# Layer 3 attention and the feed-forwards: plain mask and maximum for the fourth score group, bias and split work in other places

## The diff under test

In a feed-forward, VectorE no longer adds the output bias to x in one piece at the start: GpSimd does so in four pieces, after the normalisation and its weight splits. The two splits of half 1's norm move from before the activation splits to behind blocks 2 and 4, and the `ahead` splits to before the last addition. In the attentions the fourth group is handled as the others up to the maximum (mask on VectorE, shift on GpSimd, plain maximum on VectorE); GpSimd adds the negated maximum, and does so after the next round's first shift. The product of the value bias with the output weights leaves the start of the stage for step 4, its operands' copies for round 0 and what uses it for round 2; the additions of the bias to pairs of sequences come one pair later, and the first scores are issued ahead of the first value product.

```diff
@@ -449,9 +449,9 @@
 
-    def dve_split(self, dve, half):
+    def dve_split(self, dve, half, chunks=range(KC)):
         env = self.env
-        for c in range(KC):
+        for c in chunks:
             n = KC * self.halves.index(half) + c
@@ -1761,6 +1761,10 @@
                     .then_inc(w_lo_done, 1)
+            pool.wait_ge(norm.normed, 4)
+            for b in range(0, B, 2):
+                pool.tensor_tensor(env.x[:, b:b + 2, :], env.x[:, b:b + 2, :],
+                                   b2[:, :].unsqueeze(1).to_broadcast([P, 2, D]), ALU.add).then_inc(b2_added, 1)
             if ahead:
@@ -1812,9 +1816,8 @@
         def _(dve):
-            norm.dve_all(dve)
-            dve.tensor_tensor(env.x[:, :, :], env.x[:, :, :],
-                              b2[:, :].unsqueeze(1).to_broadcast([P, B, D]), ALU.add).then_inc(b2_added, 1)
+            norm.dve_stats(dve, 1)
+            norm.dve_normalise(dve, 1)
             for j in range(NJ):
@@ -1822,8 +1825,12 @@
                                   f32_view(act_hi[:, half, f, :]), ALU.subtract).then_inc(lo_done, 1)
-            dve.wait_ge(b2_added, 1)
+                if j in (AHEAD, AHEAD + 2):
+                    norm.dve_split(dve, 1, [(j - AHEAD) // 2])
             for b in range(B):
+                if ahead and b == B - 1:
+                    ahead.dve_split(dve, 0)
+                dve.wait_ge(b2_added, b // 2 + 1)
                 dve.wait_ge(out_up, b + 1)
@@ -1831,8 +1838,6 @@
                     ahead.dve_normalise(dve, 0)
-            if ahead:
-                ahead.dve_split(dve, 0)
 
@@ -1999,7 +2004,7 @@
     NM, NK = 8, 2
-    SCORE_STEP, FUSED = 1, 3
+    SCORE_STEP, BY_POOL, BIAS_STEP = 1, 3, 4
     L3 = "L3_xattn_"
@@ -2033,7 +2038,7 @@
         staged, shifted, bias_added = sem("staged"), sem("shifted"), sem("bias_added")
-        bias_whole = sem("bias_whole")
+        bias_whole, spread, bias_up, bias_down = sem("bias_whole"), sem("spread"), sem("bias_up"), sem("bias_down")
         scores_up = [sem(f"scores_up{j}") for j in range(TILES)]
@@ -2052,7 +2057,7 @@
         def on_pool(g):
-            return g % 4 == FUSED
+            return g % 4 == BY_POOL
 
@@ -2106,6 +2111,8 @@
                 shared.append(("norm", norm_step[s], norm_out, norm_step[s] - 1))
+            if s == BIAS_STEP:
+                shared.append(("bias", 0, bias_down, 1))
             if s in job_step:
@@ -2154,12 +2161,12 @@
                 pool.tensor_tensor(masked[:, g % NM, :, :], nmax[:, g % NM, :].unsqueeze(2).to_broadcast([P, 4, S]),
-                                   masked[:, g % NM, :, :], ALU.subtract)\
+                                   masked[:, g % NM, :, :], ALU.add)\
                     .then_inc(less_pool, 1)
...
 
-                pool.wait_ge(first_act, 3)
+                pool.wait_ge(bias_down, 1)
                 for layer in range(2):
@@ -2191,24 +2198,26 @@
                 .then_inc(wv_lo, 1)
-            for layer in range(2):
-                pool.tensor_copy(value_bias[:, layer, :, :], bias_v[layer].unsqueeze(2).to_broadcast([P, KC, P]))
+            pool.wait_ge(mask_made, 1)
             pool.memset(v_all[:, :, :, HD:HD + 1], 1.0)
             pool.memset(v_all[:, :, :, HD + 1:], 0.0).then_inc(pads_made, 1)
-            pool.wait_ge(mask_made, 1)
             stage(0)
...
             for r in range(ROUNDS):
+                add_shift(4 * r)
                 if r > 0:
                     subtract_max(4 * r - 1)
-                add_shift(4 * r)
                 add_shift(4 * r + 1)
                 add_shift(4 * r + 2)
+                add_shift(4 * r + 3)
                 p, odd = (r + 4) // 2, r % 2
-                if p < PAIRS and odd:
-                    pool.wait_ge(pair_normed, 2 * (p - 1))
-                    add_bias(*seqs(p), p // 4)
+                if r == 2:
+                    whole_bias()
+                    add_bias(0, 4, 0)
+                if 3 <= r < 2 * PAIRS - 1 and odd:
+                    pool.wait_ge(pair_normed, 2 * (p - 2))
+                    add_bias(*seqs(p - 1), (p - 1) // 4)
                 if r < 3:
@@ -2216,8 +2225,9 @@
                 if r == 0:
-                    whole_bias()
-                    add_bias(0, 4, 0)
+                    for layer in range(2):
+                        pool.tensor_copy(value_bias[:, layer, :, :],
+                                         bias_v[layer].unsqueeze(2).to_broadcast([P, KC, P])).then_inc(spread, 1)
                 if p < NORMS and odd:
@@ -2299,6 +2309,16 @@
 
+            def bias_product():
+
+                pe.wait_ge(spread, 2)
+                shared_bank_free(pe, "bias", 0)
+                for layer in range(2):
+                    for c in range(KC):
+                        mm = pe.matmul(DB[:, layer * D:(layer + 1) * D], value_bias[:, layer, c, :],
+                                       w_outs[layer][:, c, :], start=c == 0, stop=c == KC - 1)
+                mm.then_inc(bias_up, 1)
+
             def turn_norm(p):
@@ -2322,22 +2342,16 @@
             project(DB, KEY, 1).then_inc(first_up, 1)
+            scores(0)
             pe.wait_ge(wv_lo, 1)
             project(XB, VALUE, 0).then_inc(first_up, 1)
-            scores(0)
-            pe.wait_ge(pads_made, 1)
-            pe.wait_ge(first_act, 1)
-            for layer in range(2):
-                out = TB[0][:, layer * D:(layer + 1) * D]
-                for c in range(KC):
-                    mm = pe.matmul(out, value_bias[:, layer, c, :], w_outs[layer][:, c, :], start=c == 0,
-                                   stop=c == KC - 1)
-            mm.then_inc(first_up, 1)
             for s in range(LAST_STEP + 1):
...
                 if s == 0:
-                    pe.wait_ge(first_act, 3)
+                    pe.wait_ge(first_act, 2)
+                if s == 1:
+                    pe.wait_ge(pads_made, 1)
                 if s < GROUPS:
@@ -2350,6 +2364,8 @@
                     turn_norm(norm_step[s])
+                if s == BIAS_STEP:
+                    bias_product()
                 if s in job_step:
@@ -2409,9 +2425,6 @@
             act.activation(v_all[:, 0:2, :, 0:HD], XB[:, :].rearrange("p (b h d) -> p b h d", b=2, d=HD), ACT.Copy)\
-                .then_inc(first_act, 1)
-            act.wait_ge(first_up, 5)
-            act.activation(out_bias[:, :, :], TB[0][:, :].rearrange("p (l n) -> p l n", n=D), ACT.Copy)\
                 .then_inc(first_act, 1)
@@ -2425,6 +2438,10 @@
                     evict_norm(norm_step[s - 1])
+                if s - 1 == BIAS_STEP:
+                    act.wait_ge(bias_up, 1)
+                    act.activation(out_bias[:, :, :], DB[:, :].rearrange("p (l n) -> p l n", n=D), ACT.Copy)\
+                        .then_inc(bias_down, 1)
                 if s - 1 in job_step:
@@ -2440,19 +2457,9 @@
                 r, j = divmod(g, TILES)
-                dve.wait_ge(shifted, (TILES - 1) * r + j + 1)
+                dve.wait_ge(shifted, 4 * r + j + 1)
                 dve.tensor_reduce(nmax[:, g % NM, :], masked[:, g % NM, :, :], X, ALU.max, negate=True)\
                     .then_inc(max_done[g % 4], 1)
-
-            def shift_and_max(g):
-
-                r, j = divmod(g, TILES)
-                dve.wait_ge(masked_done[j], r + 1)
-                for h in range(4):
-                    own = masked[:, g % NM, h, :]
-                    ins = dve.tensor_tensor_reduce(own, own, shift_of(r), -1.0, HUGE, ALU.add, ALU.min,
-                                                   nmax[:, g % NM, h:h + 1])
-                ins.then_inc(max_done[j], 1)
 
@@ -2533,7 +2540,7 @@
                 if on:
-                    shift_and_max(4 * r + 3)
+                    maximum(4 * r + 3)
                 if p < NORMS and not odd:
...
 
```

## What the kernel has to compute

```python
# layer 2, end
h = layer_norm(x, ln_mlp_scale, ln_mlp_offset)
x = x + gelu(h @ w_fc1 + b_fc1) @ w_fc2 + b_fc2          # 256 -> 1024 -> 256

# layer 3: H = 256, NH = 16 heads of HD = 16
def attention(q, k, v, mask):
    scores = einsum('bhqd,bhkd->bhqk', q, k) / sqrt(HD)
    scores = scores * mask - 10000.0 * (1.0 - mask)
    return einsum('bhqk,bhkd->bhqd', softmax(scores), v)
ln_out = layernorm(x, ln1_s, ln1_b)
q, k, v = split(ln_out @ w_qkv + b_qkv, 3)
x = x + merge_heads(attention(q, k, v, ltor_mask)) @ w_ao + b_ao
q = layernorm(x, ln2_s, ln2_b) @ w_q + b_q
k, v = split(encoder_states @ w_kv + b_kv, 2)
x = x + merge_heads(attention(q, k, v, cross_mask)) @ w_co + b_co
ln_out = layernorm(x, ln3_s, ln3_b)
return x + gelu(ln_out @ w1 + b1) @ w2 + b2
```

## Where the time went without the edit

| | us |
|---|---|
| median of 3 runs | 1020.12 (1019.97 to 1020.56) |
| the profiled execution | 1019.65 |
| its span | 1017.9 |
| PE busy | 942.3 (93%) |
| DVE busy | 664.5 (65%) |
| ACT busy | 523.0 (51%) |
| POOL busy | 395.7 (39%) |

### One profiled run, no edit

How to read it: one execution, slowest core, us unless ns; L and a number is a source line. 1 busy time by engine, 2 the same in 40 slices (tenths; PEclk the granted TensorE clock), 3 DMA queues, 4 the chain that set the end, 5 groups by cost and what they waited for, 6 DMA issues and landing times. The chain is left out here.

```text
span 1017.9 us, 22139 instructions
## 1 busy us (share of the span) xinstructions
PE 942.3 (93%) x7153; PEld 797.2 (78%) x7153; DVE 664.5 (65%) x2254; ACT 523.0 (51%) x1503; POOL 395.7 (39%) x461
## 2 busy tenths in 40 slices
PE   6989988999999999998999999999788789999788
PEld 5846667898889999877989999998568667776568
DVE  2267678556665566575566656657693689999592
ACT  2447754554454554424545454454341478888540
POOL 2188855211332033312023311300340898887450
PEclk9879999999999999989999999999899899999899
DMA  3340003011110011000111000000320000000001
GB/s 117 74 144 2 2 2 102 11 33 35 43 41 10 31 41 41 11 32 12 32 43 43 26 16 10 0 0 1 123 67 1 1 1 2 2 2 2 1 1 43
DMA packets 30582, 30.51 MB, mean 30 GB/s; under 512 B 2955, under 2 KB 29478, under 8 KB 30502
## 3 DMA queue, kind: packets, MB, share of 16 engines
q1 hardware_dynamic: 29158, 28.34, 9.2%
q10 hardware_dynamic: 1344, 1.15, 0.3%
HBM read 28.43 MB, written 1.05 MB: 29 GB/s over the span
## 5 line engine op out<-in xcount | busy, mean ns | idle before, releaser
L1558 ACT ACTIVATE la_probs<-bank,la_nmax 128x129 f32<-128x129 f32 x256 | 91.9, 365 | 224.6 <-DVE la_nmax L1645 224.6
L1655 DVE COPY la_probsT<-bank 128x256 f32<-128x256 f32 x128 | 53.8, 421 | 160.7 <-PE bank L1437 160.7
L1313 POOL CAST la_wo_hi<-la_wo_raw 128x512 fp32r<-128x512 f32 x16 | 10.1, 630 | 321.7 <-PE bank L89 321.5
L87 PE MATMUL bank<-la_wo_hi,la_o_lo 128*128 128x256 f32 x256 | 83.0, 324 | 1.2 <-DVE x L1676 1.2
L1450 PE MATMUL bank<-la_probsT,la_v 128*128 128x128 f32 x512 | 79.8, 279 | 3.1 <-DVE la_o_lo L1671 2.5
L1415 PE MATMUL bank<-la_kT,la_qT 128*128 128x130 f32 x512 | 79.2, 277 | 1.9 <-POOL la_kT L1322 1.0
L1663 DVE TENSOR_SCALAR la_probs_n<-la_probs,la_rinv 128x129 f32<-128x129 f32 x256 | 77.9, 347 | 4.5
L87 PE MATMUL bank<-la_w_hi,ctx_lo 128*128 128x256 f32 x256 | 72.5, 283 | 1.1 <-ACT la_v L1549 1.1
L1450 PEld LDWEIGHTS bank<-la_probsT,la_v 128*128 128x128 f32 x512 | 67.5, 192 | 7.1 <-issue 6.9
L1415 PEld LDWEIGHTS bank<-la_kT,la_qT 128*128 128x128 f32 x512 | 68.0, 190 | 6.5 <-issue 6.2
L88 PE MATMUL bank<-la_wo_lo,la_o_hi 128*128 128x256 f32 x256 | 72.3, 282 | 0.0
(11 more groups left out here) (317 smaller groups left out, 2914.4 us busy)
## 6 DMA issues: line engine op xcount, KB each, us to landing
la_w_raw<-in_L_xattn_wq SPq DMA_DIRECT2D x16, 256.0 KB, 2.9
la_w_raw<-in_L_xattn_wk SPq DMA_DIRECT2D x16, 256.0 KB, 3.3
la_w_raw<-in_L_xattn_wv SPq DMA_DIRECT2D x16, 256.0 KB, 3.6
la_wo_raw<-in_L_xattn_wo SPq DMA_DIRECT2D x16, 256.0 KB, 2.7
L_xattn_w_fc<-in_L_xattn_w_fc SPq DMA_DIRECT2D x2, 1024.0 KB, 13.5
L_xattn_w<-in_L_xattn_w SPq DMA_DIRECT2D x2, 1024.0 KB, 9.4
ctx_tok<-in_ctx ACTq DMA_DIRECT2D x1, 1024.0 KB, 8.3
x<-in_x SPq DMA_DIRECT2D x1, 1024.0 KB, 7.3
```

The costliest lines, as they stand in the source:

```text
L87: pe.matmul(out, ll, rh, start=start and k == 0, stop=False)
L1558: ins = act.activation(probs[:, b % 2, h, 0:S + 1], SB[b % 2][:, h * T:h * T + S + 1], ACT.Exp, bias=nmax[:, b % 2, h:h + 1], accum_out=de ...
L1655: dve.tensor_copy(probsT[:, (b - LT) % 2, :], TB[:, 0:2 * S]).then_inc(turned_out, 1)
```

## Expected

The prediction saw three bounds: late VectorE work in both feed-forwards, the first feed-forward's end and the attentions' start, with the rounds carrying the price. 6 + 2 + 1.5 - 4 = 5.5 us faster, 1014.6 us, range 1009.0 to 1019.5.

## On the chip

New time over old: 1.0038, so close to no change.

The changed kernel took 1022.98 us (median of 12 runs, 1018.16 to 1027.59), the kernel before 1020.08 us (12 runs, 1014.85 to 1020.83). The ratio is 1.0038, with a 95% interval of 1.0019 to 1.0056: 0.4% slower.

What follows compares the result with a forecast made beforehand.

Steps and rivals of the forecast that it cites:

- Feed-forwards: Both feed-forwards: postponing VectorE's splits and output bias gives back most of one TensorE wait each, 3 us per stage, 6 together.
- Tail of the first feed-forward: End of the first feed-forward: splits moved ahead of VectorE's last addition fill an idle wait of 3.32 us, 2 us back.
- Start of the attentions: First scores start an estimated 1.5 us earlier without the value product ahead and the bias copies ahead of the keys.
- Price of the rounds: Attention rounds: GpSimd's added operation and its subtraction behind the next first shift cost 0.25 us for each of 16, 4 us.
- the rival: GpSimd limits every round, its delayed work holds TensorE 0.8 us a round, 13 us: 1023.5 us; slower by over 0.2%: 0.08.
- Bias work of the first rounds: First three attention rounds: the moved bias work roughly cancels, so no term in the sum.

## Looking back

### Why the prediction was wrong

The forecast was 5.5 us faster, 1014.6 us in 1009.0 to 1019.5; the kernel came out 0.4% slower (ratio 1.0038, 1.0019 to 1.0056), at 1022.98 us. In the forecast's own terms the two profiled executions give: 0.8 us lost in the feed-forwards up to the tail of the first instead of 6 won, 1.8 won in that tail instead of 2, 1.4 at the start of the attentions instead of 1.5, and 8.5 lost in the rounds instead of 4. Together that is 6.1 us slower.

**Main cause.** Two parts of the change lose together what neither loses alone. GpSimd got a fourth shift of 1.28 us in each attention round, and its work on the fourth group's maximum was put behind the next round's first shift. That shift waits for a mask that comes only with the next scores, so GpSimd stands idle with a ready addition behind, 1.5 us in every second cross round (13.6 us in all in the attentions, 2.0 of them ahead of the very first shift). With only three shifts it can afford this; with four, what it does last in every second round, the low part of the normed input, comes too late, and the key projection waits for it in five pairs, up to 1.2 us each and 5.1 us together. In four of the five, those of the cross attention, the projection does not even read it: its operands are the encoder states, and the kernel's code makes it wait all the same.

The runs show it from both sides. Two cross rounds took 18.7 us before and 19.5 after; with only the fourth group's shift and maximum in VectorE's custom operations again 18.6 (whole kernel 1016.59 us), with only the order put back 18.4 (1017.77 us), with only the low part computed earlier 18.8 (1020.14 us). The attentions took 173.11 us before, 180.24 after, and 171.00, 173.92 and 174.57 in these three. Their tail is part of these totals and follows the granted clock: it took 18.3 and 18.6 us in the last two, at full clock, and 19.9 to 20.2 us at 0.86 to 0.98 in the others. Against the kernel before, the ratios are 1.0038 for the changed kernel, 0.9981 with the custom operations back, 0.9991 with the order put back (0.9975 to 1.0007, apart from the changed kernel's interval) and 1.0014 with the low part earlier (0.9997 to 1.0032, not apart from it).

**Feed-forwards, forecast 6 us faster: the largest step that failed.** Layer 2's reached its first output addition 35.44 us after its start instead of 35.35; layer 3's lost 0.74 us in all. I read TensorE's wait of 3.58 us as the price of VectorE's splits of half 1 and its bias addition ahead of the activation splits, and took most of it as given back once they stood later. But VectorE worked almost without a break there (11.79 us of the 12 from 740 to 752 us before the change), and the postponed splits were due again at block 8, the first of half 1. In the changed kernel it ran seven pairs of cast and subtraction up to there, five of activations and two of half 1, from 735.45 to 748.27 us: 12.8 us for what takes 1.06 us a pair with GpSimd idle, beside GpSimd's weight casts and subtractions. TensorE's wait was 3.57 us again, now for half 1's second split. GpSimd's bias additions did not make this wait, as the first began at 749.68 us, when it was over.

They slowed VectorE behind it: two pairs of activation splits beside them took 6.3 us instead of 2.1, and TensorE waited 0.53 us more. The 32 operations of VectorE's activation splits took 26.6 us instead of 22.0, 4.6 more against the 2.8 of the addition saved. With half 1's splits first again and the addition still on GpSimd, the long wait broke up into six of 4.5 us together, 2.9 of them beside the additions or right behind, and the stage took 57.96 us instead of 57.44. What it would take with the splits postponed and the addition kept on VectorE, no run shows.

The Trainium skill (SBUF — State Buffer, "SBUF: two separate sides") says that VectorE and GpSimd share a port pair that whichever starts first holds for its whole instruction, where VectorE uses a two-port mode, or reads two SBUF inputs while GpSimd reads SBUF; the subtractions of 0.69 us alone and 1.67 us beside GpSimd's additions, and the casts of 0.42 and 1.51 us, agree with that.

**Tail of the first feed-forward, forecast 2 us faster: right.** The stage took 57.40 us instead of 59.15, 1.75 us, and that came from the splits for the next stage placed ahead of the last addition: this addition ended 56.8 us into the stage instead of 56.7, and the next stage began 0.6 us behind it instead of 2.4.

**Start of the attentions, forecast 1.5 us faster: right.** The first mask came 8.54 us into the stage instead of 9.90. In the four other kernels with this start it came after 7.25 to 8.60 us, in the two others with the old one after 9.88 and 10.01, so the size is known to about 1 us.

**Price of the rounds, forecast 4 us: right in kind, too small.** From the first mask to the next stage the attentions took 171.70 us instead of 163.21, 8.5 us more in the profiled executions: 1.7 in rounds 0 to 3, 2.1 in rounds 3 to 8, 4.4 in rounds 8 to 15 and 0.3 in the tail. I had the operation, the place of the subtraction and the rival, that late GpSimd work holds TensorE. But I priced the place at a flat 0.25 us a round for the transposes of the fourth group, and the wait struck elsewhere, at the key projection, which the code holds until the last operation in GpSimd's queue is done. The forecast added up GpSimd's work, 17.1 us in a window of 18.00, and had no term for its idle time. In the changed kernel GpSimd worked about 17.7 us of the 19.5 that two cross rounds took, and 1.5 of the rest were the wait in front of a mask with ready work behind. The rival forecast of 1023.5 us names this mechanism and lies near the measured 1022.98, but by luck: it had 13 us lost in the rounds and 9.5 won elsewhere, and the profiles show 8.5 lost and 2.4 won.

**Bias work of the first rounds, forecast to cancel: missed.** Put into round 2, its 3.9 us delayed the norm's power, and TensorE waited 4.53 us for the normed pair. Behind this wait the granted clock was 0.79 of full speed over 16 us: TensorE ran at the lower of its two levels (1.2 and 2.4 GHz) at first, and four transposes took 1.12 us instead of 0.66. Rounds 0 to 3 took 35.09 us instead of 33.37. With the order put back the wait was 3.5 us; moving the bias work behind the power and the keys in that round removed it and brought two others of 1.74 and 1.90 us. Rounds 0 to 8 took 80.29 us instead of 82.36 (79.46 before the change), so its place counts for 2.1 us there, but a tail at a lower granted clock gave 1.6 us of it back.

**What stays open.** The changed stages account for 6.1 us of the profiled execution, while the medians differ by 2.9 us; the profiled execution, at 1027.05 us, was among the slowest of the changed kernel. Its executions spread over 9.4 us, the stages ahead of the change alone took 723.86 to 729.53 us in the eight profiles, and one profile of each kernel does not show which waits vary between executions. Nor is it known what the change would cost if the key projections of the cross attention did not wait for the low part.

### What to carry to other kernels

In an in-order queue that fills up, put an operation whose input is ready ahead of one that has to wait for the next round; an order that costs nothing with slack to spare costs once work is added. Follow the queue to its last operation of a round and ask who waits for that one, since the added time arrives there; then compare what the waiting operation reads with what it waits for, as the wait may be wider than the data asks. And where an engine works without a break, postponed work comes due later and its neighbours slow its operations: add up its busy time to each point where another engine waits, and do not take the removed operation as the gain.

### What the runs showed of the hardware

VectorE's cast of 128x512 took 0.42 us with GpSimd idle, 0.96 us beside GpSimd's weight subtractions and 1.51 us beside its additions of 128x512 to x; the subtraction with two SBUF inputs took 0.69 us alone, 1.10 us beside the weight subtractions and 1.67 us beside these additions. GpSimd's operations were stretched too: its weight casts of 128x256 took 0.40 us at the least and 0.86 us beside the activation splits. The price of an operation moved between the two is thus paid on both.
